# Two-layer perceiver: layer 1's scores as three rounded products, VectorE subtracting the keys' rests, and self attention's weights reloaded per tile

## The chip, the cores and the metric

The kernel runs on one core of one Trainium2 chip. The metric is the device time of one execution in microseconds (us); lower is better. Three runs of the kernel before took 2349.7, 2350.01 and 2352.05 us, median 2350.01 us.

## The reference, cut to what matters

x is (16, 64, 256), the context is (16, 1024, 256). Six stages follow each other, each adding to x: layer 0's cross attention, self attention and feed-forward product, then layer 1's. The change lies in layer 1's cross attention and in the weights of layer 1's self attention.

```python
xn, ln = layer_norm(context), layer_norm(x)            # layer 1 cross attention
q = (ln @ Wq).reshape(b, m, 8, 64) * 0.125
k_x = rope_rotate_k((xn @ Wkv[:, :512]).reshape(b, 1024, 8, 64))
k_l = (ln @ Wkv[:, :512]).reshape(b, m, 8, 64)         # the latents' own keys
attn = softmax(q @ concat(k_x, k_l).T)                 # 1024 + 64 keys
x = x + (attn @ concat(v_x, v_l)) @ Wo

Q, K, V = X @ Wq, X @ Wk, X @ Wv                       # layer 1 self attention
x = X + gelu(softmax(Q @ (K / 8).T) @ V) @ Wpost
```

rope_rotate_k is k * cos + rotated(k) * sin.

## The kernel before, in words

**Tiles and iterations.** The 16 x 64 latents are 8 tiles t of 128 rows (two batches each). Layer 1's cross attention runs 64 iterations q = 8t + n; an iteration takes one batch b = q // 4 and one pair of heads m = q % 4. Inside the same loop, in slots that n selects, the kernel also does the self attention of tile t - 1 (its operations carry a 5 in their names) and prepares the latents of tile t + 1. In the first tile the slots hold the last tile's part of layer 0. After the loop come the last tile's self attention and the mixture of experts.

**One iteration.** TensorE computes the keys of the next iteration (keys4, line 1983) as three products of rounded halves: context high and low with weights high and low, 12 instructions of 512 columns. VectorE adds the key bias and multiplies by cos and by sin (keys4, line 1345), four 128x512 operations into kcs4. TensorE computes the scores (scores4, line 1998) with fp32 operands, the queries held in q_bd4 and the keys in kcs4. Each fp32 matmul stands in the trace as two instructions, so the four of an iteration are eight. One more product (line 2002) gives the 64 latent keys' scores. VectorE takes the maximum (peak4, lines 1352 to 1355), ScalarE the exponentials (exponentials4, line 697), VectorE scales them (weights4, lines 1361 to 1365). TensorE transposes them (transposed4, line 2009), ScalarE and VectorE copy the halves out, and TensorE averages the context with them for a pair of iterations (average4, line 2030).

**The order** is written out by hand: each engine has one program, and semaphores tie them. TensorE's order in an iteration is: the slot's work of self attention, keys of q + 1, more slot work, half of an average, transposes of q, scores of q + 1, every second time the values (line 2039). VectorE's is: maximum of q, slot work, first half of the keys of q + 1, slot work, weights of q, second half of the keys, slot work (values5 at n = 4, weights5 at n = 5, queries4 at n = 7), copy of the transposes of q, then context rows, values4 and outputs4. ScalarE's is: exponentials of q, at n = 2 and 6 the rounding of the next batch's context (context_columns, line 674), slot work, rescaled, copy of the transposes.

**Queries.** At n = 7 VectorE copies the next tile's queries to q_bd4 (line 1332), and ScalarE writes the turned ones from PSUM (turned_queries, line 682, four operations on 32 partitions) and then the latent keys (line 689). TensorE waits for both (a4_qkl) before the transposes of that iteration, because they free the banks that these go to.

**GpSimd** normalizes the context's columns (lines 492, 494) and subtracts their rounded part (line 503).

**The SP queue** issues all large loads in a fixed order, with waits between. Self attention has Wq5 and Wo5 in one buffer, loaded by turns, and Wk5 and Wv5 in one each, loaded once.

Of the kernel before, what the change touches and what calls it, by code (L numbers as in the profile page):

```python
# [63 lines left out]
def semaphores(nc, ctx, k):  # L64
    def signal(name):
# [33 lines left out]
    k.v4_xs, k.v4_xT, k.v4_q, k.p4_kl, k.a4_qkl, k.v4_const = (  # L99
        signal(n) for n in ("v4_xs", "v4_xT", "v4_q", "p4_kl", "a4_qkl", "v4_const"))  # L100
# [3 lines left out]
    k.p4_A, k.a4_u, k.p4_V, k.v4_at, k.p4_out, k.v4_x = (  # L104
        signal(n) for n in ("p4_A", "a4_u", "p4_V", "v4_at", "p4_out", "v4_x"))
# [15 lines left out]
def storage(nc, ctx, k):  # L121
# [15 lines left out]
    k.big = sb("big", [P, 8192])  # L137
# [2258 lines left out]
```

## Time and profile before

| | |
|---|---|
| median of 3 runs | 2350.01 us |
| the profiled execution: its time | 2351.53 us |
| its span | 2350.0 us |
| TensorE busy | 2234.7 us, 95% of the span |
| VectorE busy | 1532.1 us, 65% |
| ScalarE busy | 822.8 us, 35% |
| GpSimd busy | 606.0 us, 26% |
| mean granted TensorE clock | 0.977 of full speed |

PE is TensorE's matmul, PEld its weight load, DVE is VectorE, ACT ScalarE, POOL GpSimd, SPq the queue of SyncE. Times in the trace count from the start of the span. Iterations 0 to 63 of layer 1 take the stretch from about 1165 us to 2147 us. A number in brackets at the end of a timeline row is how long the engine sat idle before it, and what ended that.

### The profile page before, as it was taken

The page shows a single profiled execution, that of the slowest core. Times are in us where ns is not written, and L with a number is a line of the kernel's source. Part 1 is how long each engine was busy: PE and PEld are TensorE (multiplying, and loading weights), DVE is VectorE, ACT ScalarE, POOL GpSimd, SP SyncE. Part 2 cuts the span into 40 slices and gives each one's busy share as a digit, 9 for nine tenths or more (in the row PEclk, how much of TensorE's full clock was granted, in tenths as well). Part 3 has the DMA queues.
Part 4 walks back from the last instruction along what each step waited for, and adds up shares of the span by engine and source line. Part 5 has one row for each costly group of instructions (what it writes and reads, how often), then busy time and mean ns, then how long its engine had stood idle before and what let it go on. Part 6 is the DMA issues. An engine that isn't in the chain of part 4 may idle for free.

```text
span 2350.0 us, 34246 instructions
## 1 busy us (share of the span) xinstructions
PE 2234.7 (95%) x13420; PEld 1900.1 (81%) x13420; DVE 1532.1 (65%) x3106; ACT 822.8 (35%) x1448; POOL 606.0 (26%) x500
## 2 busy tenths in 40 slices
PE   6999999999999999999989999999999999998679
PEld 5988989889898998998857777777777777777468
DVE  6877667677676767768676666666766666654242
ACT  2334343344434434344333333332433333332210
POOL 5334222343132433123232322222222222200000
PEclk8999999999999999999989999999999999999679
DMA  6110101110101100102231212122222221210413
GB/s 216 37 37 19 37 19 37 37 37 19 37 19 37 37 28 28 35 21 90 62 112 54 72 54 78 58 67 59 64 72 72 72 72 54 72 37 18 147 55 132
DMA packets 95775, 135.64 MB, mean 58 GB/s; under 512 B 7360, under 2 KB 81024, under 8 KB 95616
## 3 DMA queue, kind: packets, MB, share of 16 engines
q1 hardware_dynamic: 95040, 132.91, 17.9%
q8 instruction: 108, 1.77, 0.3%
q10 hardware_dynamic: 576, 0.54, 0.1%
q14 instruction: 51, 0.42, 0.1%
HBM read 132.26 MB, written 1.18 MB: 57 GB/s over the span
## 4 chain that ended last, share of the span: by engine, by line
PE 85%; DVE 10%; ACT 2%; issue 2%; ACTq 0%; DVEq 0%
PE bank L1745 14%; PE bank L1718 13%; PE bank L2030 10%; PE bank L1998 9%; PE bank L1983 6%; PE bank L1728 4%; PE bank L2056 3%; PE bank L2009 2%; PE bank L1691 2%; PE bank L1755 2%; PE bank L2079 1%; PE bank L2104 1%; PE bank L2071 1%; PE bank L1762 1%; PE bank L2298 1%
## 5 line engine op out<-in xcount | busy, mean ns | idle before, releaser
L573 ACT ACTIVATE probT_high<-bank 128x512 fp32r<-128x512 f32 x256 | 139.2, 596 | 461.3 <-PE bank L1728 461.3
L1745 PE MATMUL bank<-probT_high,ctx_high 128*128 128x256 f32 x1024 | 296.5, 290 | 1.6 <-DVE probT_low L964 1.6
L1745 PE MATMUL bank<-probT_high,ctx_low 128*128 128x256 f32 x1024 | 288.8, 282 | 0.0
L1745 PE MATMUL bank<-probT_low,ctx_high 128*128 128x256 f32 x1024 | 288.7, 282 | 0.0
L436 POOL TENSOR_TENSOR ctx_high<-ctx_raw,ones 128x512 fp32r<-128x512 f32 x64 | 72.9, 1138 | 714.5 <-DVE stats_c L882 714.5
L2030 PE MATMUL bank<-probT,ctx_buf 128*128 128x256 f32 x1024 | 236.6, 385 | 4.9 <-issue 2.9
L1998 PE MATMUL bank<-kcs,q_bd 128*128 128x512 f32 x512 | 232.4, 597 | 1.4 <-DVE kcs L1345 1.4
L2030 PEld LDWEIGHTS bank<-probT,ctx_buf 128*128 128x128 f32 x1024 | 193.7, 192 | 38.9 <-issue 6.4
L503 POOL TENSOR_TENSOR ctxT_low<-xn,ctxT_high 128x512 fp32r<-128x512 f32 x64 | 86.6, 1384 | 521.0 <-ACT ctxT_high L674 521.0
L1718 PE MATMUL bank<-ctxT_high,qp_high 128*128 128x512 f32 x512 | 213.3, 417 | 5.2 <-DVE qp_low L910 5.2
L944 DVE TENSOR_REDUCE mx<-bank 128x1 f32<-128x1024 f32 x128 | 156.3, 1221 | 76.0 <-PE bank L1718 75.5
L1718 PE MATMUL bank<-ctxT_high,qp_low 128*128 128x512 f32 x512 | 201.7, 394 | 0.0
L1345 DVE SCALAR_TENSOR_TENSOR kcs<-bank,kbias,rope 128x512 f32<-128x512 f32 x256 | 179.6, 743 | 33.9 <-PE bank L1983 33.1
L1718 PE MATMUL bank<-ctxT_low,qp_high 128*128 128x512 f32 x512 | 201.0, 393 | 0.0
L1745 PEld LDWEIGHTS bank<-probT_high,ctx_high 128*128 128x128 f32 x1024 | 193.7, 189 | 3.5 <-DVE probT_low L964 1.8
L1745 PEld LDWEIGHTS bank<-probT_low,ctx_high 128*128 128x128 f32 x1024 | 193.7, 189 | 1.7 <-issue 1.7
L1745 PEld LDWEIGHTS bank<-probT_high,ctx_low 128*128 128x128 f32 x1024 | 193.4, 189 | 0.0
L697 ACT ACTIVATE prob<-bank,few 128x1024 f32<-128x1024 f32 x64 | 71.4, 1115 | 331.3 <-DVE few L1355 331.3
L964 DVE TENSOR_TENSOR probT_low<-bank,probT_high 128x512 fp32r<-128x512 f32 x256 | 164.6, 685 | 33.5 <-ACT probT_high L573 32.2
L1998 PEld LDWEIGHTS bank<-kcs,q_bd 128*128 128x128 f32 x512 | 93.2, 192 | 94.9 <-issue 94.7
L565 ACT ACTIVATE prob<-bank,nb 128x1024 f32<-128x1024 f32 x128 | 143.1, 1118 | 69.5 <-DVE nb L951 69.1
L1728 PE MATMUL bank<-ident,prob 128*128 128x128 f32 x1024 | 134.3, 274 | 6.3 <-DVE qp_low L910 4.4
(321 smaller groups left out, 4580.4 us busy)
## 6 DMA issues: line engine op xcount, KB each, us to landing
ctxT_raw<-in_ctx_T SPq DMA_DIRECT2D x16, 1024.0 KB, 4.9
ctx_raw<-in_ctx SPq DMA_DIRECT2D x16, 1024.0 KB, 5.6
xn<-in_ctx_T SPq DMA_DIRECT2D x16, 1024.0 KB, 5.0
big<-stats_rows SPq DMA_DIRECT2D x64, 256.0 KB, 5.8
ctx_buf<-in_ctx SPq DMA_DIRECT2D x16, 1024.0 KB, 5.5
big<-in_L_attn_Wq SPq DMA_DIRECT2D x8, 1024.0 KB, 5.0
big<-in_L_attn_Wpost SPq DMA_DIRECT2D x8, 1024.0 KB, 5.4
big<-in_L_ffn_W SPq DMA_DIRECT2D x8, 1024.0 KB, 8.1
```

Of the source, the lines that this page charges most:

```text
L503: pool.tensor_tensor(k.ctxT_hl4[1][:, kk, cols], k.stage4[:, kk, cols], k.ctxT_hl4[0][:, kk, cols], ALU.subtract).then_inc(k.g_cT, 1)
L565: act.activation(k.prob1[pr][:, :], k.banks[pr][:, :], ACT.Exp, bias=k.nb1[pr][:, 0:1], scale=SCALE1, accum_out=k.rs1[pr][:, 0:1]).then_in ...
L573: act.activation(k.probT1[0][:, hf * 4:(hf + 1) * 4, pr * P:(pr + 1) * P], TP[hf].rearrange("p (c q) -> p c q", c=4), ACT.Copy).then_inc(k ...
L944: dve.tensor_reduce(k.mx1[pr][:, :], k.banks[pr][:, :], AX.X, ALU.max).then_inc(own.sem, 1)
L964: dve.tensor_tensor(k.probT1[1][at], TP[hf].rearrange("p (c q) -> p c q", c=4), k.probT1[0][at], ALU.subtract).then_inc(k.v1_PTlow, 1)
L1345: m = dve.scalar_tensor_tensor(k.kcs4[:, part, cols], KPS[:, cols], k.kbias4[:, m_:m_ + 1], k.rope4[:, part, cols], ALU.add, ALU.mult)
L1718: m = pe.matmul(k.banks[pr][:, cols], k.qp1[q % 2][a][:, kk, pr * P:(pr + 1) * P], k.ctxT_hl[b][c][:, kk, cols], start=kk == 0 and a + c == 0,
L1728: m = pe.transpose(TP[c // 4][:, (c % 4) * P:(c % 4 + 1) * P], k.prob1[pr][:, c * P:(c + 1) * P], ident[:, :])
L1745: m = pe.matmul(U[:, kk * 2 * P:(kk + 1) * 2 * P], k.ctx_hl[b][a][:, c, kk * P:(kk + 1) * P], k.probT1[p][:, c, :], start=c == 0 and a + p ...
L1983: m = pe.matmul(KPS[:, cols], k.w_k4_hl[w][:, kk, m_ * P:(m_ + 1) * P], k.ctxT_hl4[c][:, kk, cols], start=kk == 0 and w + c == 0, stop=kk ...
L1998: pe.matmul(SPS[:, cols], k.q_bd4[:, part, m_, b % 2, :], k.kcs4[:, part, cols], start=part == 0, stop=part == 1)
L2030: m = pe.matmul(U[:, kk * 2 * P:(kk + 1) * 2 * P], src, k.probT4[s % 2][:, c, :], start=c == 0, stop=c == KC)
```

## The change

Scores use rounded halves too. The queries are stored as high (fp32r) and low (the rest, fp32r), and so are the keys. Per iteration ScalarE rounds the keys (keys_high, four 128x512 copies) and VectorE subtracts (keys_low4, four 128x512 subtractions). TensorE makes 12 products of 512 columns instead of four fp32 ones, and two fp32 products with the latent keys instead of one. Both query halves are turned by ScalarE, from SBUF. GpSimd zeroes the new query buffers once. On ScalarE the context's rounding moves behind keys_high. Self attention has two weight buffers, and all four weights are loaded for each tile: Wq5, then Wv5 in one, Wk5, then Wo5 in the other. The broadcast rows of the statistics move to other places, and with them some waits of the SP queue. The rest of the diff renames semaphores.

```diff
@@ storage
+    k.kcs4_hl = sb("kcs4_high", [P, 2, CTX], dt=F32R), kcs4_low
+    k.kcs4 = k.big[:, 2048:4096].rearrange("p (n c) -> p n c", n=2)
...
+    k.Wq5, k.Wk5 = (k.big[:, n * 2048:(n + 1) * 2048] for n in range(2, 4))
+    k.Wv5, k.Wo5 = k.Wq5, k.Wk5
@@ sync_program
     rows4(0)
+    sp.wait_ge(k.p1_PV, 4 * B)
+    rows4(1)
     sp.wait_ge(k.g_cT, 4 * B + 4)
     columns4(1)
+    sp.wait_ge(k.p1_OB, 8 * T)
     pieces4(1, range(4))
-    sp.wait_ge(k.p1_PV, 4 * B)
-    rows4(1)
-    sp.wait_ge(k.v1_x, T)
-    sp.dma_start(k.Wq5, rows("L1_attn_Wq")).then_inc(k.d_w5, 16)
-    sp.dma_start(k.Wk5, rows("L1_attn_Wk")).then_inc(k.d_w5, 16)
     for t in range(T):
         if t >= 2:
             sp.wait_ge(k.p5_out, t - 1)
-            sp.dma_start(k.Wq5, rows("L1_attn_Wq")).then_inc(k.d_w5, 16)
+            sp.dma_start(k.Wk5, rows("L1_attn_Wk")).then_inc(k.d_w5[1], 16)
...
             sp.wait_ge(k.p5_qkv, 3 * t - 2)
-            sp.dma_start(k.Wo5, Wo5_rows).then_inc(k.d_w5, 16)
+            sp.dma_start(k.Wv5, rows("L1_attn_Wv")).then_inc(k.d_w5[0], 16)
+            sp.wait_ge(k.p5_qkv, 3 * t - 1)
+            sp.dma_start(k.Wo5, Wo5_rows).then_inc(k.d_w5[1], 16)
         if t < T - 1:
             pieces4(2 * t + 2, range(2, 4))
+        if t:
+            sp.wait_ge(k.p5_qkv, 3 * t)
+            sp.dma_start(k.Wq5, rows("L1_attn_Wq")).then_inc(k.d_w5[0], 16)
@@ scalar_program
+    def turned_queries(t):
+        for part in range(2):
+            act.wait_ge(k.v4_q, 4 * t + 2 * part + 2)
+            for h in range(2):
+                for u in range(2):
+                    at, to, cols = h * S + (1 - u) * 32, h * S + u * 32, slice(h * S, (h + 1) * S)
+                    m = act.activation(k.q4_hl[part][to:to + 32, 1, :, :, cols], k.q4[part][at:at + 32, 0, :, :, cols],
+                                       ACT.Copy, scale=1.0 - 2.0 * u)
         m.then_inc(k.a4_qkl, 1)
+
+    def keys_high(q, half):
+        cols = slice(half * BANK, (half + 1) * BANK)
+        for part in range(2):
+            act.wait_ge(k.v4_kcs, 4 * q + 2 * half + part + 1)
+            act.activation(k.kcs4_hl[0][:, part, cols], k.kcs4[:, part, cols], ACT.Copy).then_inc(k.a_high, 1)
...
-            if n % 4 == 2 and b + 1 < B:
-                context_columns(b + 1)
...
             if t and n == 7:
                 transposed5(t - 1)
+            if q + 1 < 8 * T:
+                keys_high(q + 1, 0)
+            if n % 4 == 2 and b + 1 < B:
+                context_columns(b + 1)
+            if q + 1 < 8 * T:
+                keys_high(q + 1, 1)
@@ vector_program
     def queries4(t, ps):
...
+        dve.wait_ge(k.v4_q, 4 * t + 2)
+        for h in range(2):
+            r = slice(h * S, (h + 1) * S)
+            dve.tensor_tensor(k.q4_hl[1][r, 0, :, :, r], ps[r, :].rearrange("p (m b q) -> p m b q", m=M4, b=BT),
+                              k.q4_hl[0][r, 0, :, :, r], ALU.subtract).then_inc(k.v4_q, 1)
...
+    def keys_low4(q, half):
+        cols = slice(half * BANK, (half + 1) * BANK)
+        for part in range(2):
+            dve.wait_ge(k.a_high, L0 + 4 * q + 2 * half + part + 1)
+            dve.tensor_tensor(k.kcs4_hl[1][:, part, cols], k.kcs4[:, part, cols], k.kcs4_hl[0][:, part, cols],
+                              ALU.subtract).then_inc(k.v_low, 1)
...
             weights4(q)
             if q + 1 < 8 * T:
+                keys_low4(q + 1, 0)
                 keys4(q + 1, 1)
...
             if t and n == 5:
                 weights5(t - 1)
+            if q + 1 < 8 * T:
+                keys_low4(q + 1, 1)
             transposed4(q)
@@ tensor_program
     def scores4(q):
...
         for half in range(2):
-            pe.wait_ge(k.v4_kcs, 2 * q + half + 1)
             cols = slice(half * BANK, (half + 1) * BANK)
-            for part in range(2):
-                pe.matmul(SPS[:, cols], k.q_bd4[:, part, m_, b % 2, :], k.kcs4[:, part, cols], start=part == 0,
-                          stop=part == 1)
+            pe.wait_ge(k.a_high, L0 + 4 * q + 2 * half + 2)
+            for a in range(2):
+                pe.matmul(SPS[:, cols], high[a], k.kcs4_hl[0][:, a, cols], start=a == 0, stop=False)
+                pe.matmul(SPS[:, cols], low[a], k.kcs4_hl[0][:, a, cols], start=False, stop=False)
+        for half in range(2):
+            cols = slice(half * BANK, (half + 1) * BANK)
+            pe.wait_ge(k.v_low, L0 + 4 * q + 2 * half + 2)
+            for a in range(2):
+                pe.matmul(SPS[:, cols], high[a], k.kcs4_hl[1][:, a, cols], start=False, stop=a == 1)
         if q:
             pe.wait_ge(k.v4_PT, 2 * q - 1)
-        pe.matmul(MISC[:, 0:S], k.q_bd4[:, 0, m_, b % 2, :], k.kl4[:, m_, b % 2, :], start=True,
-                  stop=True).then_inc(k.p4_S, 1)
+        for u in range(2):
+            m = pe.matmul(MISC[:, 0:S], k.q4[u][:, 0, m_, b % 2, :], k.kl4[:, m_, b % 2, :], start=u == 0, stop=u == 1)
+        m.then_inc(k.p4_S, 1)
```

## Rows read from the trace of the kernel before

**Rows 1.** The page of the profile, parts 1, 4 and 6.

```profile
PE 2234.7 (95%) x13420; PEld 1900.1 (81%) x13420; DVE 1532.1 (65%) x3106; ACT 822.8 (35%) x1448; POOL 606.0 (26%) x500
...
PE 85%; DVE 10%; ACT 2%; issue 2%; ACTq 0%; DVEq 0%
...
big<-in_L_attn_Wq SPq DMA_DIRECT2D x8, 1024.0 KB, 5.0
```

**Rows 2.** Busy time (PE, PEld, DVE, ACT, POOL) in iterations 37, 39, 32-39.

```profile
1739.55:1756.08 16.53, 16.53 (x93) 13.27 (x93) 13.91 (x22) 3.62 (x7) 0.00 (x0) 1.00 0.21 65
...
1766.68:1784.71 18.03, 17.90 (x109) 14.63 (x108) 13.16 (x22) 6.01 (x12) 10.10 (x8) 1.00 0.36 112
sum 123.66, PE 122.83 PEld 95.42 DVE 82.86 ACT 42.07 POOL 31.91; mean PE 15.35 PEld 11.93 DVE 10.36 ACT 5.26 POOL 3.99
```

**Rows 3.** Timeline, TensorE, iteration 29: start, duration, line [idle before].

```profile
1620.17 0.40 PE L1983 MATMUL bank<-ctxT_high,w_k_low 128*128 128x512 f32 x1
...
1622.22 0.39 PE L1983 MATMUL bank<-ctxT_high,w_k_low 128*128 128x512 f32 x1
...
1627.42 3.60 PE L1998 MATMUL bank<-kcs,q_bd 128*128 128x512 f32 x8
...
1630.85 0.33 PE L2002 MATMUL bank<-kl,q_bd 128*128 128x64 f32 x2
...
1631.02 1.11 PE L2039 MATMUL bank<-u,w_v 128*128 128x128 f32 x8
```

**Rows 4.** Single lines of the kernel: ns, min/median/max.

```profile
L1434 DVE TENSOR_TENSOR sm<-sm,sum x8: 1224/1224/1225, 1380.1 to 2202.0; 128x1024 f32<-128x1024 f32 x8
...
L674 ACT ACTIVATE ctxT_high<-xn x64: 614/623/631, 1155.1 to 2069.2; 128x512 fp32r<-128x512 f32 x64
...
L1324 DVE TENSOR_TENSOR lat<-xs,gb x16: 407/416/1396, 1167.4 to 1965.7; 64x256 f32<-64x256 f32 x16
```

**Rows 5.** Timeline, VectorE, iteration 29 and the start of 30.

```profile
1624.71 1.41 DVE L1345 SCALAR_TENSOR_TENSOR kcs<-bank,kbias,rope 128x512 f32<-128x512 f32 x2
...
1627.56 1.23 DVE L1434 TENSOR_TENSOR sm<-sm,sum 128x1024 f32<-128x1024 f32 x1
...
1632.81 1.23 DVE L1352 TENSOR_REDUCE few<-bank 128x1 f32<-128x1024 f32 x1
```

**Rows 6.** Timeline, iteration 38: ScalarE, VectorE, TensorE.

```profile
1759.11 2.18 ACT L674 ACTIVATE ctxT_high<-xn 128x512 fp32r<-128x512 f32 x4
...
1760.34 1.40 DVE L1345 SCALAR_TENSOR_TENSOR kcs<-bank,kbias,rope 128x512 f32<-128x512 f32 x2
...
1762.88 3.60 PE L1998 MATMUL bank<-kcs,q_bd 128*128 128x512 f32 x8
```

**Rows 7.** Timeline, iteration 39: VectorE, ScalarE, TensorE.

```profile
1772.68 1.40 DVE L1332 COPY q_bd<-bank 64x512 f32<-64x512 f32 x2
...
1774.12 2.39 ACT L682 ACTIVATE q_bd<-bank 32x512 f32<-32x512 f32 x4 [3.81 <-DVE q_bd L1332]
1776.53 0.60 ACT L689 ACTIVATE kl<-bank 128x512 f32<-128x512 f32 x1
...
1774.05 3.62 PE L2030 MATMUL bank<-probT,ctx_buf 128*128 128x256 f32 x16
...
1777.94 0.27 PE L2007 MATMUL bank<-ident,prob 128*64 128x128 f32 x1
```

**Rows 8.** TensorE after idle stretches; a window (granted clock third from last).

```profile
1169.87 3.67 PE L1998 MATMUL bank<-kcs,q_bd 128*128 128x512 f32 x8 [1.39 <-DVE kcs L1345]
...
2140.67 5.38 PE L2030 MATMUL bank<-probT,ctx_buf 128*128 128x256 f32 x16 [2.88 <-issue]
...
2140.60:2144.00 3.40, 3.33 (x8) 2.73 (x9) 0.70 (x1) 0.00 (x0) 0.00 (x0) 0.53 0.02 5
```

**Rows 9.** Timeline, TensorE, iteration 1, in the first tile.

```profile
1200.33 0.42 PE L2007 MATMUL bank<-ident,prob 128*64 128x128 f32 x1 [5.06 <-DVE xT L875]
```

**Rows 10.** Timeline, VectorE, iteration 34.

```profile
1702.19 1.48 DVE L872 TENSOR_SCALAR xs<-x,mv,rstd 128x256 f32<-128x256 f32 x1
```

More of the change, by code:

```diff
@@ L23 @@
 PIECE = CTX // 4
+L0 = 4 * 8 * T
 EPS = 1e-5
@@ L136, in storage @@
     k.ident, k.ones = sb("ident", [P, P]), sb("ones", [P, P])
-    k.big = sb("big", [P, 8192])
+    with ExitStack() as tmp:
+        k.big = sb("big", [P, 8192], tmp)
+    q4_low, kcs4_low = sb("q4_low", [P, 2, M4, BT, P], dt=F32R), sb("kcs4_low", [P, 2, CTX], dt=F32R)
+    sb("weights5", [P, 4096])
     k.st6, k.mv = sb("st6", [P, T, 6]), sb("mv", [P, T, 2])
@@ L249, in storage, with row4 @@
         [k.big[:, 4096 * n + 2048:4096 * n + 4096].rearrange("p (f d) -> p f d", d=D) for n in range(2)]
+def row4(k, at):
+    if at < 16:
+        start = (0 if at < 4 else 4096) + at % 2 * 2 * PIECE
+        row = k.big[:, start:start + 2 * PIECE]
+    else:
+        row = k.region[:, 8192 + at % 2 * 2 * PIECE:8192 + (at % 2 + 1) * 2 * PIECE]
+    return row.rearrange("p (n c) -> p n c", n=2)
 def bank(k, n):
@@ L483, in pool_program, with columns_normed4 @@
         rows(b, 1)
-    def columns_normed4(b):
+    def columns_normed4(b, pieces):
         pool.wait_ge(k.d_ctxT[b % 2], 16 * (B // 2 + b // 2 + 1))
-        for n in range(4):
-            row, at = k.row4[n % 2], k.stage4[:, :, n * PIECE:(n + 1) * PIECE]
+        for n in pieces:
+            row, at = row4(k, 4 * b + n), k.stage4[:, :, n * PIECE:(n + 1) * PIECE]
             pool.wait_ge(k.d_row[n % 2], 16 * (2 * b + n // 2 + 2 - n % 2))
@@ L495, in columns_normed4, with queries_zeroed @@
                                ALU.mult).then_inc(k.g4_normed, 1)
+    def queries_zeroed():
+        pool.wait_ge(k.p1_proj, 8 * T)
+        pool.wait_ge(k.g4_normed, 4)
+        for part in k.q4_hl:
+            for a in range(2):
+                one = k.ones[:, 0:1].unsqueeze(2).broadcast_to([P, M4 * BT, P])
+                pool.tensor_tensor(part[:, a, :, :, :].rearrange("p m b q -> p (m b) q"), one, one,
+                                   ALU.subtract).then_inc(k.g4_made, 1)
     def columns_low4(b):
@@ L504, in columns_low4 @@
                                    ALU.subtract).then_inc(k.g_cT, 1)
-    columns_normed4(0)
+    columns_normed4(0, range(4))
+    queries_zeroed()
     columns_low4(0)
@@ L764, in scalar_program @@
     act.wait_ge(k.d_w4, 5 * 16)
-    turned_queries(0, bank(k, 0))
+    turned_queries(0)
     latent_keys(0, bank(k, 2))
+    for half in range(2):
+        keys_high(0, half)
     deviation(T - 1, 1)
@@ L1204, in latents4_second @@
         dve.wait_ge(own.sem, own.next())
-        dve.tensor_tensor(k.xs4[:, :], k.xs4[:, :], k.gb4[:, 3, :], ALU.add).then_inc(k.v4_xs, 1)
+        dve.tensor_tensor(k.xs4[:, :], k.xs4[:, :], k.gb4[:, 3, :], ALU.add).then_inc(k.v_lx, 1)
     def latents4_columns(t, ps):
@@ L1455, in vector_program @@
         keys4(0, half)
+    for half in range(2):
+        keys_low4(0, half)
     rows_normed(k.xs2[:, :], T - 1, 1)
@@ L1976, in keys4 @@
         if q:
-            pe.wait_ge(k.v4_kcs, 2 * (q - 1) + half + 1)
+            pe.wait_ge(k.v4_kcs, 4 * (q - 1) + 2 * half + 2)
         if m_ == 0:
@@ L2101, in outputs5 @@
         pe.wait_ge(k.a5_gelu, t + 1)
-        pe.wait_ge(k.d_w5, 16 * (4 + 2 * t))
+        w = k.Wo5 if t < T - 1 else k.Wo5_last
+        pe.wait_ge(k.d_w5[1], 16 * (2 * t + 2))
         for pair in range(M5):
-            m = pe.matmul(TP[0][:, 0:D], k.aT5[:, pair, :], k.Wo5[:, pair, :], start=pair == 0, stop=pair == M5 - 1)
+            m = pe.matmul(TP[0][:, 0:D], k.aT5[:, pair, :], w[:, pair, :], start=pair == 0, stop=pair == M5 - 1)
         m.then_inc(k.p5_out, 1)
@@ L2121, in tensor_program @@
     scores4(0)
[L2122 removed]
+    pe.wait_ge(k.g4_made, 8)
     for t in range(T):
```

165 lines of the change are left out of this document (88 added, 77 removed).

## The prediction

> **What bounds the kernel now.** I read the page first: TensorE is busy for 95% of the span and holds 85% of the chain that ended last [rows 1]. Then I cut layer 1's loop at the starts of the row maxima (line 1352), which gives each iteration its length, and asked for the busy time in the eight iterations of tile 4, which stands for tiles 2 to 6. TensorE works 122.8 us of 123.7, VectorE 82.9, ScalarE 42.1 [rows 2]. So taking work from TensorE would be worth its full price, as long as nothing else becomes late. The average hides how uneven the iterations are: in iteration 37 (n = 5) VectorE has 13.9 us of 16.5, in 39 (n = 7) 13.2 of 18.0 [rows 2]. Last I read the timelines of single iterations, to see which engine hands over to TensorE just in time.
>
> **TensorE's saving.** Rounded passes of 512 columns start every (1622.22 - 1620.17) / 9 = 0.228 us [rows 3], so the 12 new ones take 2.74 us. The fp32 scores run from 1627.42 to 1630.85, 3.43 us; the latent keys' product that follows takes 1631.02 - 1630.85 = 0.17 us and is now made twice [rows 3]. An iteration saves 3.43 - 2.74 - 0.17 = 0.52 us, 64 iterations 33.3 us.
>
> **What is added beside TensorE.** A VectorE tensor_tensor takes 1.224 us for 1024 elements and 0.416 us for 256 [rows 4], so some 0.69 us for 512. Two of one form overlap a little (line 1345's pairs take 1.41 us [rows 5]); a pair of subtractions is about 1.25 us, four are 2.5 us. ScalarE's rounding copies take 2.18 us for four [rows 6], so 0.6 us for the first key part and 1.1 us for a pair. Per tile VectorE goes from 82.9 to about 83 + 20 + 1.4 (two 64x512 subtractions of the queries, as line 1332's pair [rows 7]) = 104 us and ScalarE from 42 to 42 + 18 + 2 = 62 us, both well under 124. In total there is room. In order there is not, since these engines run strictly by their programs: behind each keys_low4 on VectorE stand the second half of the keys, the copy of the transposes and the next maximum, and TensorE waits for all of them.
>
> **Iteration n = 5, tiles 1 to 7.** VectorE starts the second half of the keys at 1624.71 and ends self attention's weights5 at 1628.8 [rows 5]. Now the first pair of subtractions goes ahead of that: keys to 1627.35, weights5 to 1630.1, second pair to 1631.35. TensorE begins the scores at 1627.42 [rows 3] and, ten passes later, at 1629.7, wants that second pair: it waits 1.65 us, 7 x 1.65 = 11.6 us. Behind it VectorE still has the transposes' copy, a context row step and values4, so the next maximum starts at 1635.2, not 1632.81 [rows 5].
>
> **Iteration n = 6.** From there the chain is VectorE's. In iteration 38 the weights end at 1760.34, and ScalarE's context rounding starts at 1759.11 and takes 2.18 us [rows 6]. It now stands between the two halves of keys_high: first half to 1760.2, context to 1762.4, second half to 1763.65; TensorE has transposed and done the first four passes by 1762.6. With the late start and this wait, iterations 5 and 6 together give 1.9 us more than before where the passes alone give 1.0 less. That is 2.9 us, 1.65 of which is counted: 7 x 1.25 = 8.8 us.
>
> **Iteration n = 7, tiles 0 to 6.** The queries' high copies end 1.25 us later (1775.35 for 1774.1 [rows 7]), their subtractions at 1776.8. ScalarE turns the first half from 1775.4 to 1777.7, the second to 1779.9 at the spacing of rows 6 (0.55 us each, eight of them instead of four), and the latent keys' copy (0.60 us [rows 7]) ends at 1780.45. TensorE waits for it before its transposes, which started at 1777.94 [rows 7]. That is a stall of 2.5 us, 7 x 2.5 = 17.5 us. After an idle stretch of 2.88 us the granted clock in the trace fell to 0.53, the lower of its levels (1.2 GHz), and the average that followed took 5.38 us instead of 3.62 [rows 7, 8]; after 1.39 us the scores ran at 3.67, unslowed [rows 8]. 2.5 us is nearer to the first, so I add 7 x 1.7 = 12 us, with 0 as the lower bound.
>
> **Smaller waits.** At n = 2 VectorE normalizes the latents of self attention last (line 872, 1.48 us [rows 10]), TensorE needs them at once and VectorE is now later by up to two pairs less its idle time: 0.7 us. At n = 1 the query columns' copy moves behind the first pair: 0.3 us. 7 x 1.0 = 7 us, bounds 2 and 12. In the first tile TensorE already waits for VectorE's slot work, 5.06 us in iteration 1 [rows 9], and the first pair goes straight onto that path; so it does in iteration 0, and ahead of the loop four subtractions stand before the first maximum: 1.25 + 1.25 + 1.5 = 4 us. Iterations n = 0, 3 and 4 have self attention's matmuls on TensorE and slack of more than 1 us, which covers both pairs; if it were gone, each would lose up to 1.25 us.
>
> **VectorE against GpSimd.** The new subtractions read two SBUF operands while GpSimd streams. Line 1324 does the same; its median is 0.416 us, its maximum 1.396, and line 1434 never varies [rows 4]. So a pair on the path costs between 0 and 1.0 us more. Three pairs on the path per tile (n = 2, 6, 7) in seven tiles make 0 to 21 us; since most of line 1324's executions are not slowed, I take about a third, 7 us.
>
> The Trainium skill, "SBUF — State Buffer", section "Who interferes with whom", says that a tensor_tensor with both inputs in SBUF contends with GpSimd's reads over a shared pair of ports, and that the one that comes second is fully blocked. Line 1324's slow executions agree with it, line 1434's do not show it.
>
> **Weights' DMAs and the rest.** The change adds 14 loads of 1 MB, each landing in about 5.0 us [rows 1]. Each is issued when the buffer is free, at least ten microseconds before its use, so they are hidden behind an iteration of some 17 us; if that cover were gone, each would show its 5 us. On the SP queue the waits that precede the statistics rows and columns end in the same iterations as before, so those are moved by nothing that counts. GpSimd's zeroing falls into its idle time at the end of layer 0. After the loop nothing on the path changes: 0.
>
> **The sum.** -33.3 + 11.6 + 8.8 + 17.5 + 12 + 7 + 4 + 7 = +34.6 us. The profiled execution took 2351.5 us, 1.5 over the median, so the forecast is 2350.0 + 34.6, given as 2385 us. Bounds for this case: n = 5 and 6 from 12 to 28, the stall at n = 7 from 15 to 20, the clock 0 to 12, small waits 4 to 16, collisions 0 to 21; not all at one end together, 2360 to 2408.
>
> **The rivals.**
> The clock holds. The stalls at n = 7 are shorter than the one after which it fell, and it stays at 2.4 GHz: 2385 - 12 = 2373 us. For it: the idle stretch of 1.39 us that cost nothing [rows 8].
> The ports decide. Every pair that meets GpSimd pays the 1.0 us of line 1324's slowest: 2385 + 14 = 2399 us. For it: GpSimd is busy 10.1 us in iteration 39 [rows 2]. Against it: line 1434. The skill's rule named above points the same way, with the instruction that comes second blocked each time.
> TensorE stays the bound: faster. ScalarE's and VectorE's added work falls into their idle time everywhere and TensorE keeps its 33 us: 2350 - 33 = 2317 us, or some 2334 with a quarter of the 68 us that I add. Its place is the point where TensorE asks for the second pair of rests and, at n = 7, for the turned queries; it decides as soon as the waits there stay under 0.52 us an iteration on average. For it: 82.9 + 21 of 124 us on VectorE [rows 2]; against it: the order at n = 5 and 7, worked out above.
> Waits and saving cancel: 2350 us.
>
> **How the numbers follow.** Forecast 0.36, clock holds 0.24, ports 0.18, faster 0.15, cancel 0.07. A measurement of this kernel can tell about 0.2%, 4.7 us, from no change. The cancelling case is split, 0.05 within that bound and 0.02 above: slower 0.80, same 0.05, faster 0.15. The range leaves out the faster case and the tail above the ports' case: 2350 to 2408.
>
> **What the profile will show.** Scores in 12 instructions of one line with 0.23 us spacing; VectorE's tensor_tensor near 0.69 us, 256 of them; TensorE idle before line 2009 or 2007 once per tile for about 2.5 us, released by ScalarE's latent-keys copy, with the granted clock at half behind it; idle inside the scores at n = 5 (about 1.6 us, released by the subtraction) and n = 6 (released by ScalarE's rounding). The prediction is wrong if TensorE's idle time in the loop stays under 30 us, or if it waits on weights.

## The result, and the profile after

The changed kernel takes 2434.57 us (median of 4 runs, 2428.73 to 2438.35) where the kernel before, run beside it, takes 2349.86: ratio 1.0356, 95% interval 1.0334 to 1.0378. It is 84.7 us slower; 34.6 us were forecast, and 2434.6 lies above the range (2350 to 2408).

From the page of the changed kernel: the engines' busy times, the chain that ended last by engine, and the group of the new subtractions (busy us, mean ns of one | idle before).

```profile
PE 2234.7 (92%) x13804; PEld 1967.4 (81%) x13804; DVE 1762.9 (72%) x3378; ACT 986.8 (41%) x1736; POOL 639.7 (26%) x504
...
PE 70%; DVE 21%; issue 4%; ACT 4%; ACTq 0%; DVEq 0%
...
L1421 DVE TENSOR_TENSOR kcs_low<-big,kcs_high 128x512 fp32r<-128x512 f32 x256 | 253.5, 1029 | 1.7
```

Of the chain, 15% has moved from TensorE to the engines that feed it [rows 1]. The surprise is one number: a subtraction takes 1029 ns on average, not 690.

The spread of those subtractions and of GpSimd's (ns, minimum/median/maximum), changed kernel:

```profile
L1421 DVE TENSOR_TENSOR kcs_low<-big,kcs_high x256: 675/686/1775, 1172.7 to 2220.2; 128x512 fp32r<-128x512 f32 x128
...
L551 POOL TENSOR_TENSOR ctxT_low<-xn,ctxT_high x64: 1257/1710/1752, 1157.5 to 2156.7; 128x512 fp32r<-128x512 f32 x64
```

The undisturbed one is 0.686 us, as estimated (0.69). The slowest is 1.09 us longer, and GpSimd's own subtraction has a median of 1.71 us where 1.26 is its fastest. Laid over GpSimd's program, the 256 subtractions of VectorE fall apart cleanly: 89 take more than 0.75 us, and a GpSimd instruction was already running when each of these started. Another 28 overlap GpSimd and still take 0.69 us; in 27 of these GpSimd's instruction started after theirs, and in the last one the two started within 0.01 us of each other.

What TensorE waited for in the loop and the last tile (total us, times, longest), changed kernel:

```profile
PE bank L2094 <- ACT kl L744: 31.5, 7, 7.1
PE bank L2085 <- DVE kcs_low L1421: 25.8, 24, 1.4
PE bank L2079 <- ACT kcs_high L740: 21.8, 17, 2.1
```

These three are new, and they are the three that the prediction named: transposes behind the latent keys' copy, scores behind the subtraction, scores behind ScalarE's rounding. No wait on a weight's load stands in the list.

**Where the time came in.** I cut both loops at the row maxima (line 1352 before, 1427 after) and subtracted the lengths of the iterations. The first column is the forecast's own terms without its 7 us for collisions; the third is the experiment e2_small_gpsimd, below.

| us over the kernel before | forecast without collisions | after | e2_small_gpsimd |
|---|---|---|---|
| ahead of the loop and first tile | +4.0 | +21.9 | +5.9 |
| n = 0, mean of later tiles | -0.5 | +0.0 | +0.0 |
| n = 1 and 2 | -0.0 | +1.4 | -0.9 |
| n = 3 and 4 | -1.0 | -0.3 | -0.8 |
| n = 5 and 6 | +1.9 | +3.5 | +1.5 |
| n = 7 (six of them) | +3.7 | +5.3 | +4.2 |
| last maximum, in all | +27.6 | +85.8 | +30.3 |

After the last maximum nothing is added.

**Iteration 38 (n = 6)**, timeline of the changed kernel: start, duration, engine, line [idle before, what ended it].

```profile
1813.68 1.14 ACT L740 ACTIVATE kcs_high<-big 128x512 fp32r<-128x512 f32 x2
1814.72 2.18 ACT L722 ACTIVATE ctxT_high<-xn 128x512 fp32r<-128x512 f32 x4
1814.92 2.38 DVE L1421 TENSOR_TENSOR kcs_low<-big,kcs_high 128x512 fp32r<-128x512 f32 x2
1815.42 5.92 POOL L551 TENSOR_TENSOR ctxT_low<-xn,ctxT_high 128x512 fp32r<-128x512 f32 x4 [24.34 <-ACT ctxT_high L722]
...
1817.21 1.40 DVE L1413 SCALAR_TENSOR_TENSOR big<-bank,kbias,rope 128x512 f32<-128x512 f32 x2
1817.99 1.29 ACT L740 ACTIVATE kcs_high<-big 128x512 fp32r<-128x512 f32 x2 [1.08 <-DVE big L1413]
1818.65 3.25 DVE L1421 TENSOR_TENSOR kcs_low<-big,kcs_high 128x512 fp32r<-128x512 f32 x2
1819.33 0.50 PE L2079 MATMUL bank<-kcs_high,xn_high 128*128 128x512 f32 x1 [1.62 <-ACT kcs_high L740]
...
1821.95 0.73 PE L2085 MATMUL bank<-kcs_low,xn_high 128*128 128x512 f32 x2 [0.97 <-DVE kcs_low L1421]
```

Both pairs of subtractions run beside GpSimd and take 2.38 and 3.25 us instead of 1.28. Note the second rounding at 1817.99: ScalarE had finished the context 1.08 us before and waited for VectorE's keys, which stood behind the slow pair. So the wait in the scores is named after ScalarE, but VectorE's collision made it.

**Iteration 31 (n = 7)**, the same view:

```profile
1694.37 2.36 DVE L1421 TENSOR_TENSOR kcs_low<-big,kcs_high 128x512 fp32r<-128x512 f32 x2
1694.38 1.80 POOL L530 TENSOR_TENSOR xn<-xn,region 128x512 f32<-128x512 f32 x1 [6.46 <-DMA region<-stats_rows]
...
1699.40 2.55 ACT L731 ACTIVATE xn_high<-xn_high 32x512 fp32r<-32x512 f32 x4 [0.69 <-DVE xn_high L1395]
...
1701.96 2.54 ACT L731 ACTIVATE q_low<-q_low 32x512 fp32r<-32x512 f32 x4
...
1704.53 0.60 ACT L744 ACTIVATE kl<-bank 128x512 f32<-128x512 f32 x1
...
1705.17 0.30 PE L2094 MATMUL bank<-ident,prob 128*64 128x128 f32 x1 [4.07 <-ACT kl L744]
1705.31 1.66 PE L2096 MATMUL bank<-ident,prob 128*128 128x128 f32 x8
```

and windows behind that wait (TensorE's granted clock is the third figure from the end):

```profile
1705.50:1708.00 2.50, 2.50 (x11) 2.26 (x10) 1.84 (x4) 0.72 (x2) 2.07 (x2) 0.51 0.00 0
...
1708.00:1710.00 2.00, 2.00 (x8) 1.58 (x7) 0.77 (x3) 0.00 (x0) 0.00 (x0) 0.76 0.00 0
```

TensorE waits 4.07 us for the copy at the end of the chain that the prediction drew, and then runs at 0.51 of full clock, the lower level (1.2 GHz).

### The profile page after: what moved, and what is told of

Read it like the earlier page. It is cut to its first block, busy times and chain, and to the rows that moved or that the text cites. A ratio compares the mean times of both kernels' runs of the same rounds, so it can differ in the third digit from the quotient of the medians.

```text
span 2433.6 us, 35620 instructions
## 1 busy us (share of the span) xinstructions
PE 2234.7 (92%) x13804; PEld 1967.4 (81%) x13804; DVE 1762.9 (72%) x3378; ACT 986.8 (41%) x1736; POOL 639.7 (26%) x504
## 4 chain that ended last, share of the span: by engine, by line
PE 70%; DVE 21%; issue 4%; ACT 4%; ACTq 0%; DVEq 0%
PE bank L1825 13%; PE bank L1798 13%; PE bank L2117 5%; DVE kcs_low L1421 5%; PE bank L1808 4%; PE bank L2063 4%; DVE big L1413 3%; PE bank L2143 2%; PE bank L1771 2%; PE bank L2085 2%; PE bank L2079 2%; PE bank L2080 2%; PE bank L2096 2%; PE bank L1835 2%; PE bank L2186 1%
## 5 line engine op out<-in xcount | busy, mean ns | idle before, releaser
L1421 DVE TENSOR_TENSOR kcs_low<-big,kcs_high 128x512 fp32r<-128x512 f32 x256 | 253.5, 1029 | 1.7
L551 POOL TENSOR_TENSOR ctxT_low<-xn,ctxT_high 128x512 fp32r<-128x512 f32 x64 | 96.6, 1541 | 480.3 <-ACT ctxT_high L722 480.3
L740 ACT ACTIVATE kcs_high<-big 128x512 fp32r<-128x512 f32 x256 | 155.4, 628 | 161.8 <-DVE big L1413 159.4
L1413 DVE SCALAR_TENSOR_TENSOR big<-bank,kbias,rope 128x512 f32<-128x512 f32 x256 | 179.5, 742 | 36.3 <-PE bank L2063 34.8
```

Of the source, the lines that this page charges most:

```text
L740: act.activation(k.kcs4_hl[0][:, part, cols], k.kcs4[:, part, cols], ACT.Copy).then_inc(k.a_high, 1)
L1413: dve.scalar_tensor_tensor(k.kcs4[:, part, cols], KPS[:, cols], k.kbias4[:, m_:m_ + 1], k.rope4[:, part, cols], ALU.add, ALU.mult).then_in ...
L1421: dve.tensor_tensor(k.kcs4_hl[1][:, part, cols], k.kcs4[:, part, cols], k.kcs4_hl[0][:, part, cols], ALU.subtract).then_inc(k.v_low, 1)
```

## The experiments

Every kernel is the changed one with the edit shown. "Iteration n = 6 gives +1.5" means longer than in the kernel before by that much, maximum to maximum, as in the table above.

**What the splitting costs in all (e1_split_once).** The keys are rounded and subtracted only ahead of the loop; TensorE's passes stay.

```diff
@@ ScalarE, in the loop
-                keys_high(q + 1, 0)
...
-                keys_high(q + 1, 1)
@@ VectorE, in the loop
-                keys_low4(q + 1, 0)
...
-                keys_low4(q + 1, 1)
@@ scores4
-                pe.matmul(SPS[:, cols], high[a], k.kcs4_hl[1][:, a, cols], start=False, stop=a == 1)
+                pe.matmul(SPS[:, cols], high[a], k.kcs4_hl[0][:, a, cols], start=False, stop=a == 1)
```

> The changed kernel with the keys split only for iteration 0; from then on the four rounding copies on ScalarE and the four subtractions on VectorE are left out, and all 12 passes of 512 columns read the rounded keys of iteration 0. TensorE's work is that of the changed kernel. Theory (the split work stands in line in front of what TensorE waits for): the passes then give their 31 to 33 us, and only the turned queries at n = 7 (about 1.7 us a tile, since they start 2.4 us earlier) and some 3 us at the start remain: 2325 to 2340 us. Rival (the passes, the clock or the weights' loads cost the time): above 2400 us.

Measured: 2344.82 us (2343.26 to 2345.2), ratio 0.9961 [0.9947, 0.9976]. The splitting in the loop costs 2434.6 - 2344.8 = 90 us. It is 5 us above the range expected, mostly because iterations other than n = 7 are only 0.38 to 0.45 us shorter than before, behind the first tile: that is TensorE's saving, bare. n = 7 stays 1.5 us longer, since TensorE still waits for the latent keys' copy (13.6 us in 7 waits).

**GpSimd's work made small (e2_small_gpsimd).** VectorE's and ScalarE's programs are untouched. From the second batch on, GpSimd normalizes and subtracts 8 columns instead of 512 at a time; the rest is left out.

```diff
@@ GpSimd, columns_normed4
+            few = 8 if b else PIECE
...
@@ GpSimd, columns_low4
-            cols = slice(hf * BANK, (hf + 1) * BANK)
+            cols = slice(hf * BANK, hf * BANK + (8 if b else BANK))
```

> The changed kernel with GpSimd's work in layer 1's loop cut to 8 columns per operation (normalizing and subtracting the context's columns, from the second batch on; the rest of the columns stays as it was). Theory (VectorE's subtractions, with two SBUF inputs, wait for GpSimd's operations): their mean falls from 1029 ns to about 690, no one above 750, the waits inside the scores at n = 2 and 6 go, and the time falls by 25 to 45 us, to 2390 to 2410. Rival (the order alone makes the waits, collisions fall into idle time): mean falls too, but the time by less than 10 us.

Measured: 2379.21 us (2376.2 to 2383.71), ratio 1.0107 [1.0084, 1.0131]. More than half of the loss, 55.4 us, is gone though no instruction of VectorE's was taken away, and more than the 25 to 45 us expected. This is what GpSimd's work costs the changed kernel. The kernel before lost little to it: there all of TensorE's waits from 1236 us to the last maximum add up to 9.7 us. The subtractions' group in this kernel, from 1165 to 2230 us:

```profile
L1422 DVE TENSOR_TENSOR kcs_low<-big,kcs_high 128x512 fp32r<-128x512 f32 x256 | 167.3, 689 | 1.7
```

They take 689 ns each, and none is over 709. n = 2 goes from +1.98 to -0.35 and n = 6 from +1.53 to -0.46. n = 5 stays at +2.00: there GpSimd was idle anyway.

**Context's rounding behind both halves of the keys (e4_context_last).**

```diff
@@ ScalarE, in the loop
-            if n % 4 == 2 and b + 1 < B:
-                context_columns(b + 1)
             if q + 1 < 8 * T:
                 keys_high(q + 1, 1)
+            if n % 4 == 2 and b + 1 < B:
+                context_columns(b + 1)
```

> The changed kernel with ScalarE's rounding of the next context (n = 2 and 6) behind both halves of keys_high instead of between them. In the changed kernel ScalarE already sits idle before the second half there, waiting for VectorE, so it is not the rounding itself that TensorE waits for. Theory (GpSimd's four subtractions, which follow that rounding, block VectorE's): they now start some 4 us later, behind most of VectorE's pairs; iterations 2 and 6 fall from +1.9 against before to between -0.4 and +0.5, some 20 to 30 us in all, to 2403 to 2415. Rival (GpSimd's later end makes TensorE wait for the context's rests instead): under 8 us or slower.

Measured: 2406.99 us (2404.0 to 2408.58), ratio 1.0239 [1.0224, 1.0254], 27.6 us less. Iteration 46 of this kernel, again n = 6, same view:

```profile
1927.14 1.28 DVE L1421 TENSOR_TENSOR kcs_low<-big,kcs_high 128x512 fp32r<-128x512 f32 x2
...
1929.78 1.35 DVE L1421 TENSOR_TENSOR kcs_low<-big,kcs_high 128x512 fp32r<-128x512 f32 x2
1930.31 2.18 ACT L722 ACTIVATE ctxT_high<-xn 128x512 fp32r<-128x512 f32 x4
1930.46 0.50 PE L2079 MATMUL bank<-kcs_high,xn_high 128*128 128x512 f32 x1 [0.56 <-ACT kcs_high L740]
1931.01 5.02 POOL L551 TENSOR_TENSOR ctxT_low<-xn,ctxT_high 128x512 fp32r<-128x512 f32 x4 [28.58 <-ACT ctxT_high L722]
```

GpSimd's subtractions wait for the context's rounding, so the move starts them at 1931.01, when VectorE's second pair is just done. Both engines run unslowed, the waits of 1.62 and 0.97 us shrink to 0.56, and n = 6 gives -0.45. Of the 128 pairs 17 are still slowed, for 58 in the changed kernel. n = 2 keeps +1.45, for another reason. In iteration 34 of this kernel:

```profile
1733.04 2.18 ACT L722 ACTIVATE ctxT_high<-xn 128x512 fp32r<-128x512 f32 x4
...
1735.24 1.28 ACT L774 ACT_TABLE_LOAD   x1
1736.53 0.20 ACT L774 ACTIVATE sd<-sd 128x1 f32<-128x1 f32 x1
...
1736.96 0.66 DVE L933 TENSOR_SCALAR xs<-x,mv,rstd 128x256 f32<-128x256 f32 x1
...
1737.77 0.41 PE L1739 MATMUL bank<-ident,xs 128*128 128x128 f32 x2 [2.07 <-DVE xs L933]
```

The moved rounding now stands right ahead of self attention's standard deviation on ScalarE, VectorE's latents (line 933) wait for that, and TensorE for them: 14.5 us in 7 waits.

**Latent keys ahead of the turned queries (e3_latents_first).**

```diff
-                turned_queries(t + 1)
                 latent_keys(t + 1, TP[1])
+                turned_queries(t + 1)
...
-                pe.wait_ge(k.a4_qkl, 2 * t + 4)
+                pe.wait_ge(k.v4_q, 4 * t + 8)
+                pe.wait_ge(k.a4_qkl, 2 * t + 3)
```

> The changed kernel with the latent keys' copy ahead of the turned queries on ScalarE at n = 7, so that TensorE's transposes no longer wait for the eight turning copies, only the next scores do. Theory (the turned queries make the 4.07 us stall, and the granted clock falls behind it): the stall splits, the transposes run at the full clock; 2 to 3.5 us less per tile in seven tiles, 14 to 25 us, to 2410 to 2421. Rival (VectorE is late there anyway): under 5 us.

Measured: 2420.29 us (2416.62 to 2423.72), ratio 1.0283 [1.0264, 1.0302], 14.3 us less. n = 7 gives +1.1 to +5.0. Half of the wait only moves: the scores now stand for the turned queries (16.7 us in 7 waits) and the transposes for the low queries' subtraction (5.4 us).

**Weights' loads made small (e5_small_weights).** Of each Wk5 and Wv5 reloaded in the loop, 8 of the 512 columns are loaded; the rest is left out.

```diff
-            sp.dma_start(k.Wk5, rows("L1_attn_Wk")).then_inc(k.d_w5[1], 16)
+            sp.dma_start(k.Wk5[:, :, 0:8], rows("L1_attn_Wk")[:, :, 0:8]).then_inc(k.d_w5[1], 16)
```

> The changed kernel with the added loads of self attention's key and value weights (13 of 1 MB, tiles after the first) cut to 8 columns each; the projections then read what the buffers hold. Theory (the loads are hidden): within 3 us of the changed kernel, 2432 to 2438. Rival (the loads or their places on the SP queue hold up others): 2365 to 2425.

Measured: 2436.88 us (2434.96 to 2438.44), ratio 1.0353 [1.0337, 1.037]. Nothing changes; the added loads are hidden.

**The second pair ahead of weights5 at n = 5 (e8_rests_first).**

```diff
-            if t and n == 5:
-                weights5(t - 1)
             if q + 1 < 8 * T:
                 keys_low4(q + 1, 1)
+            if t and n == 5:
+                weights5(t - 1)
```

> The changed kernel with the second pair of subtractions ahead of self attention's weights5 on VectorE at n = 5. Theory (order: TensorE's last two passes wait for a pair that stands behind 2.75 us of other work): iteration 5 falls from +2.0 against before to about 0 or below in seven tiles, 10 to 17 us less, 2418 to 2425. Rival (VectorE is full there, so the next maximum is as late as before): under 4 us, since weights5 then stands in front of the transposes' copy.

Measured: 2443.77 us (2440.77 to 2444.06), ratio 1.0394 [1.0379, 1.041], 9 us more. TensorE no longer waits for the subtraction at n = 5, but n = 5 is as long as before the edit (+2.16 for +1.93): the product with the latent keys then waits for the transposes' copy (8.8 us in 7 waits). What bounds n = 5 is not the place of the pair but the length of VectorE's program. Here is its part in iteration 45 of the changed kernel, without a gap of idle time from the first row to the next maximum:

```profile
1934.01 1.29 DVE L1421 TENSOR_TENSOR kcs_low<-big,kcs_high 128x512 fp32r<-128x512 f32 x2
1935.21 1.41 DVE L1413 SCALAR_TENSOR_TENSOR big<-bank,kbias,rope 128x512 f32<-128x512 f32 x2
...
1939.20 1.28 DVE L1421 TENSOR_TENSOR kcs_low<-big,kcs_high 128x512 fp32r<-128x512 f32 x2
...
1941.21 2.34 DVE L1238 TENSOR_TENSOR ctx_buf<-ctx_buf,gb 128x1024 f32<-128x1024 f32 x2
1943.47 0.60 DVE L1458 COPY attn<-bank 64x128 f32<-64x128 f32 x2
1944.11 1.23 DVE L1427 TENSOR_REDUCE few<-bank 128x1 f32<-128x1024 f32 x1
```

Most of the rest came in at n = 7 (+6.97 and +9.39 in two tiles, for +5.05 and +5.08). The cause there is open; e5_small_weights, which differs from the changed kernel in the weights' loads alone, has +7.16 and +5.98 in the same two tiles, so part of it is scatter from run to run.

**Rests on GpSimd (e6_gpsimd_rests, e7_both_orders).** GpSimd makes the rests in three of four iterations (not where it subtracts the context's), and e3's order; e7 has e4's order too.

```diff
@@ GpSimd
+        if q + 1 < 8 * T and m_ != 2:
+            keys_low4(q + 1)
@@ VectorE
-                keys_low4(q + 1, 0)
+                if m_ == 2:
+                    keys_low4(q + 1, 0)
...
-            if q + 1 < 8 * T:
+            if q + 1 < 8 * T and m_ == 2:
                 keys_low4(q + 1, 1)
```

> All keys' rests by GpSimd (four subtractions an iteration), except at q % 4 = 2, where VectorE keeps them; GpSimd's context work comes behind them in its program; latent keys first on ScalarE at n = 7, as above. Theory: no pair of VectorE's stands in line at n = 0, 1, 3, 4, 5, 7, so n = 5 and n = 7 lose their waits (about 2 and 2 us a tile beyond the 14 us of the other order), but a pair on GpSimd takes 2.6 us instead of 1.3: 2390 to 2405. Rival (GpSimd's longer operations come late for TensorE in every iteration): above 2430.

> The same, and ScalarE's context rounding behind both halves of keys_high. Theory: iterations 2 and 6 come back too, 20 to 30 us less than the kernel without it: 2365 to 2382. To beat the kernel before, every iteration would have to give its 0.4 us. Rival: GpSimd's context rests come late for TensorE's keys at n = 3 and 7, and the two orders cancel: above 2390.

Measured: e6 2416.2 us (2410.09 to 2424.08), ratio 1.0282 [1.0257, 1.0306]; e7 2401.45 us (2400.56 to 2406.8), ratio 1.0216 [1.0199, 1.0233]. Both are slower than expected. On GpSimd a subtraction takes 1.44 us on average, and n = 0 goes from +0.0 to +2.6 us. Freeing VectorE did not pay as I had thought, because GpSimd's work meets VectorE's other instructions. At n = 0 these are the context rows: the normalizing of the context's columns, which GpSimd now does behind its rests (in iteration 32 from 1709.55 to 1714.87), falls on them. The rival's number for e7 came true, but not its reason: TensorE waits for the context's rests for 1.9 us in all. Iteration 32 in e7, then in e10_both_dve below, which has the same orders with all rests on VectorE:

```profile
1710.53 4.49 DVE L1240 TENSOR_SCALAR ctx_buf<-ctx_buf,mean_c,rstd_c 128x256 f32<-128x256 f32 x4
```

```profile
1695.51 1.37 DVE L1229 TENSOR_SCALAR ctx_buf<-ctx_buf,mean_c,rstd_c 128x256 f32<-128x256 f32 x4
```

At n = 5 it is a step of weights5. The same line in the changed kernel and in e7 (min/median/max):

```profile
L1509 DVE TENSOR_TENSOR sm<-sm,sum x8: 1224/1225/1225, 1405.3 to 2284.6; 128x1024 f32<-128x1024 f32 x8
```

```profile
L1520 DVE TENSOR_TENSOR sm<-sm,sum x8: 1224/1934/1945, 1402.0 to 2257.7; 128x1024 f32<-128x1024 f32 x8
```

This is the line (1434 before) that "never varies" in the prediction [rows 4]. It varies as soon as GpSimd works beside it.

**Both orders, rests on VectorE (e10_both_dve), and on GpSimd at n = 5 alone (e11_gpsimd_at_5).** The first is e3 and e4 together. The second adds:

```diff
@@ GpSimd
+        if q + 1 < 8 * T and q % 8 == 5:
+            keys_low4(q + 1)
@@ VectorE
+                if q % 8 != 5:
                     keys_low4(q + 1, 0)
```

> Both orders on ScalarE changed at once (latent keys ahead of the turned queries, context's rounding behind the second half of keys_high), VectorE keeps all rests. Alone they gave 14 and 28 us. If they act at different places (n = 7, and n = 2 and 6), both gains add: 2390 to 2396 us, with n = 5 still 2.0 us longer than before. The rival: both relieve the same wait of iteration 7, which starts later or earlier with n = 6, and the sum is smaller: 2400 to 2407 us.

> As the kernel with both orders, and GpSimd makes the rests in iterations n = 5 alone, where it is idle and VectorE's program is full; elsewhere VectorE keeps them. If VectorE's full program is what makes n = 5 longer, n = 5 gains what GpSimd's slower subtractions (1.44 us each) leave of it, 0.6 to 1.6 us in each of 7 tiles: 4 to 11 us less than the kernel with both orders alone. The rival: the scores then wait for GpSimd as long as they waited for VectorE (four subtractions of 1.44 us behind the second rounding), and nothing is gained, within 2 us.

Measured: e10 2385.94 us (2383.92 to 2393.8), ratio 1.0156 [1.0133, 1.0179]; e11 2382.28 us (2375.85 to 2385.84), ratio 1.0127 [1.0105, 1.0148]. The two orders give 48.6 us together, more than 14.3 + 27.6, and the time is 4 us below the range expected: n = 7 falls to +1.6. e11 takes n = 5 from +1.99 to +1.51 in the profile, just short of the 0.6 that was the least expected, and the intervals of the two kernels overlap. Its iteration n = 5 shows why it is so little:

```profile
1894.75 6.54 POOL L570 TENSOR_TENSOR kcs_low<-big,kcs_high 128x512 fp32r<-128x512 f32 x4 [28.08 <-ACT kcs_high L751]
...
1898.23 1.93 DVE L1520 TENSOR_TENSOR sm<-sm,sum 128x1024 f32<-128x1024 f32 x1
...
1900.88 3.71 DVE L1249 TENSOR_TENSOR ctx_buf<-ctx_buf,gb 128x1024 f32<-128x1024 f32 x2
1901.26 2.25 POOL L530 TENSOR_TENSOR xn<-xn,region 128x512 f32<-128x512 f32 x1
```

VectorE has two pairs less, but the last step of weights5 takes 1.93 for 1.22 us and the context rows 3.71 for 2.34; 2.1 of the 2.6 us return as blocked time. e11 has the lowest median of the kernels that do all the work, though it is not told apart from e10, and it is still 1.3% slower than the one before.

**The clock (e12_high_turned).** Only the high half of the queries is turned; the turned low half stays zero.

```diff
@@ ScalarE, turned_queries
-        for part in range(2):
+        for part in range(1):
@@ TensorE
+                pe.wait_ge(k.v4_q, 4 * t + 8)
                 pe.wait_ge(k.a4_qkl, 2 * t + 4)
```

> ScalarE turns only the high half of the queries; the turned low half stays zero (left out). At n = 7 that takes 2.54 us off the 4.07 us for which TensorE waits for the latent keys' copy, and leaves about 1.5 us. If the clock's fall belongs to the long stall, TensorE stays at its upper level behind it and n = 7 falls from 5.05 us over the kernel before to 1.0 to 1.6 us: 2406 to 2412 us. If the clock falls behind 1.5 us too, only the stall itself is gained: 7 x 2.54 = 18 us, 2416 to 2419 us. If the granted clock costs nothing beyond the stall, the same 18 us and no slowed instruction before or after.

Measured: 2407.57 us (2406.11 to 2410.85), ratio 1.0239 [1.0224, 1.0254]. Iteration 31 in this kernel, and the clock behind the wait; then the same for iteration 39, where the wait is 2.63 us:

```profile
1692.94 0.27 PE L2094 MATMUL bank<-ident,prob 128*64 128x128 f32 x1 [1.56 <-issue]
```

```profile
1692.90:1696.00 3.10, 3.06 (x18) 2.71 (x19) 2.31 (x4) 1.04 (x2) 3.02 (x3) 1.00 0.33 51
...
1823.60:1826.60 3.00, 3.00 (x18) 2.63 (x19) 2.79 (x7) 0.98 (x2) 2.38 (x2) 1.00 0.38 26
```

The stall is 1.56 us where it was 4.07, and the clock stays at its upper level. n = 7 falls from +5.31 to +1.34 (mean of six): 2.51 us of that is the stall, the other 1.46 us is what the lower clock cost, net. Taken directly, TensorE's stretch from the first transpose to the latent keys' product is 5.40 us in iteration 31 of the changed kernel (1705.17 to 1710.57) and 3.77 us here (1692.94 to 1696.71).

Which stall brings the clock down is less plain. In e2_small_gpsimd the stalls of tiles 1 to 6 are all 3.02 to 3.04 us; behind five of them the clock fell, behind the one of tile 2 it did not. Windows behind the stalls of tiles 2 and 1 there:

```profile
1544.40:1547.40 3.00, 3.00 (x18) 2.67 (x19) 2.17 (x6) 1.03 (x2) 0.00 (x0) 1.00 0.00 0
1417.30:1420.30 3.00, 3.00 (x13) 2.78 (x14) 1.69 (x5) 1.04 (x2) 0.00 (x0) 0.55 0.02 5
```

**What the change could give (e9_split_once_latents_first).** e1 and e3 together, with the same work left out as in e1.

> Two edits together: the keys are split only at iteration 0 (the rests and roundings of the other iterations are left out, and the last passes of the scores read the rounded keys instead of the rests), and ScalarE copies the latent keys ahead of the turned queries. It shows what the change could give at most on TensorE in this order. If what is left of the stall at n = 7 without the split is only the place of the latent keys' copy behind eight turned copies, the 13.6 us that TensorE still waited for that copy go, less the saving already seen: 2331 to 2337 us. The rival: the turned queries then hold the next scores or the next maximum just as long, and it stays at 2343 to 2346 us.

Measured: 2332.98 us (2328.71 to 2338.76), ratio 0.9922 [0.9899, 0.9944]. Even with the splitting free of cost, and in the better order, the three passes bring 18 us, not 33: n = 7 keeps +0.7, the other iterations -0.38 to -0.45.

## Why the prediction was wrong, point by point

**The step that failed is the term for VectorE against GpSimd.** It took "about a third" of 0 to 21 us, 7 us; the collisions cost 55 us (e2, which takes GpSimd's work away wherever it meets VectorE). That alone is 48 of the 50 us between forecast and result. Without them the forecast was 2378 us, and e2 took 2379.2. That it comes so near is in part luck: in the table some 10 us forecast too little (n = 0, 3, 4, 7 and the first tile) stand against some 8 us too much (n = 1, 2, 5 and 6). Three things were mis-sized in that term.
- The reason against it was no evidence. Line 1434 never varied because it runs at n = 5, and GpSimd is idle there: [rows 2] show 0.00 (x0) for it in iteration 37. In e7 and e11, with GpSimd at work, the same line takes 1.93 us. The sample for the price should have been taken from where GpSimd was busy. The trace of the kernel before had one, the context rows (ns, min/median/max), 25 of whose 128 executions are slow, 21 of them at n = 7:

```profile
L1168 DVE TENSOR_SCALAR ctx_buf<-ctx_buf,mean_c,rstd_c x128: 396/401/1500, 1185.8 to 2107.5; 128x256 f32<-128x256 f32 x128
```

  The slowest is 1.1 us longer than the median, and in e2 no execution of it is over 0.411 us.
- The price. "Between 0 and 1.0 us more" for a pair: in the changed kernel 58 of 128 pairs are slowed, 27 by some 1.1 us or less and 31 by more, mostly 2.0 us (as at 1818.65 above), since each of the two can be blocked. Over all pairs that is 87 us of VectorE's time; GpSimd's work costs 55 us at the end.
- The count. Three pairs per tile in seven tiles left out that at n = 2 and 6 both pairs collide every time that a next context is to be rounded, since ScalarE's context rounding, which the change puts between the two roundings of the keys, is what starts GpSimd. Pairs at n = 3 and 4 collide too. e4 shows it: with that rounding moved, the pairs take 1.28 and 1.35 us. The first tile was priced at nothing here: it and what lies ahead of the loop went from +5.9 to +21.9 us.

The rival "ports decide" had the mechanism and stopped at 2399 us, since it used the same count and price. The Trainium skill, "SBUF — State Buffer", section "Who interferes with whom", says: "Issue order, not op shape, decides who blocks." The trace agrees: all 89 slowed subtractions started while a GpSimd instruction ran, 27 of the 28 that met one and kept 0.69 us had started before it, and each engine is slowed in its turn (0.686 to 1.775 us on VectorE, 1.26 to 1.71 on GpSimd).

**TensorE's saving** was 0.52 us an iteration and is 0.43 (e1), 5.8 us less over 64. The passes start 0.23 us apart, as said; about half of the difference is the second product with the latent keys, which was mis-sized. The first row of each kind in iteration 31 of the changed kernel:

```profile
1710.57 0.33 PE L2089 MATMUL bank<-kl,xn_high 128*128 128x64 f32 x2
1710.73 0.39 PE L2089 MATMUL bank<-kl,q_low 128*128 128x64 f32 x2
1710.95 1.11 PE L2126 MATMUL bank<-u,w_v 128*128 128x128 f32 x8
```

The first one takes 0.16 us, the second 0.22, for the 0.17 forecast.

**n = 5 and 6.** Forecast +1.9 together; +1.5 without collisions and +3.5 with them. TensorE's wait for the second pair was 1.34 us (forecast 1.65). But the reason given for n = 6, that the context's rounding holds up the second half of the keys, is wrong: in e2 it stands in the same place and n = 6 is 0.46 us shorter than before. All of the loss was at n = 5, from VectorE's full program (e8), and the wait at n = 6 was the collision's.

**n = 7.** The mechanism and its order were right, the stall was 4.07 us in iteration 31 and in the mean of tiles 1 to 6, for 2.5: 1.08 of the difference is the first pair's collision, about 0.5 the eight turned copies (from 1699.40 to 1704.5, 5.1 us for 4.5). **The clock** fell behind every one of these stalls, at 1.46 us a time (e12) for 1.7. But the forecast put it at a stall of 2.5 us, and there no run bears it out: at n = 7 it stayed up behind 1.56 and 2.63 us (e12) and once behind 3.03 (e2). That the term came true is owed to a stall longer than the one forecast. The length of the stall alone does not decide it either: in iteration 4 of the kernel before, TensorE idled for 2.21 us before 1240.87 and its clock was 0.50 from 1243.1 to 1246.4.

**Smaller waits.** Without collisions n = 1 and 2 give -0.9 for 0.0: the 1.0 us taken for them was not due. VectorE's latents came late only where ScalarE's order made them late (e4), which the prediction had not looked at. n = 0 shows +0.0 for -0.5, also in e2, but that is in the main where the cut falls. In tile 1 TensorE waits 2.11 us for VectorE's latents for 0.93 before. In tiles 2 to 6 it waits for nothing: in iteration 32 its last score product starts at 1726.25 and its next work at 1726.47, while VectorE, busy with context rows, starts the maximum at 1727.05. There n = 0 gives -0.06 and n = 1 -0.6, so most of the saving comes back one iteration later.

**Right:** the weights' loads at 0 (e5), the tail at 0, and the sign. The three new waits stand where they were forecast, though the one at n = 6 has another cause.

## What to carry to other kernels

Before costing an instruction on VectorE, list what GpSimd does in the same microseconds; take its price from executions that overlapped with GpSimd, and let those that did not say nothing. Where an edit reorders a third engine, ask whom that engine starts: here ScalarE's order decided whether VectorE and GpSimd met, and moving one call gained 28 us. And an average of 65% busy on an engine is no room, if it has one iteration (n = 5) in which its program runs without a gap into what the next one waits for.

## What the runs showed of the hardware that was not expected

- A 128x512 subtraction on VectorE with both operands in SBUF took 0.686 us alone and up to 1.775 beside GpSimd; 128x1024 took 1.22 alone and 1.93 beside it, and up to 2.30 for line 1249 in e11. GpSimd's own 128x512 instructions went from 1.26 to 1.71 us in the median (line 551), the longest to 2.35 (line 532).
- Of the two that met, the one that started second was slowed: 89 of 89 slowed subtractions of the changed kernel started while a GpSimd instruction ran.
- A tensor_scalar on VectorE, with one tensor in SBUF as input, met the same fate: 128x256 took 0.40 us in the median and up to 1.50 in the kernel before, and never over 0.411 with GpSimd's work made small (e2).
- TensorE's granted clock was 0.51 after an idle stretch of 4.07 us and 1.00 after one of 1.56 us, in the same iteration of two kernels. After stretches of 3.02 to 3.04 us in one kernel (e2) it stayed up once and fell five times.
